# Routing weights in a mixture-of-experts block: the whole part is written to memory alone, and the first spread copy goes ahead of the bias rows

### What does this kernel compute?

```python
logits = tokens @ router_w.T
probs = softmax(logits)
rw, re = top_k(probs, 2)
rw = rw / maximum(rw.sum(-1), 1e-12)
combine = zeros((N, 8)).at[arange(N)[:, None], re].set(rw)
out = tokens
for e in range(8):
    h = gelu(tokens @ w1[e] + b1[e])
    y = h @ w2[e] + b2[e]
    out = out + combine[:, e:e + 1] * y
```

### Which lines change?

The write of `comb_parts` to memory is split in two: the whole part (row 0) is written as soon as it is there, the high and low parts (rows 1 and 2) after the low part. DVE makes the whole part ahead of the fifth product and waits for the transpose only, and ACT makes the high part behind it. The first spread copy is issued ahead of the bias copies and has no wait for the products of experts 0 and 1 any more; the bias copies get a wait for the second write.

```diff
             def rows_to_memory(it, u):
+                sp.wait_ge(parts_ready, after(it, u, PARTS, 1))
+                sp.dma_start(comb_rows[u % 2, 0], comb_parts[:, u % 2, 0, :].bitcast(F32)).then_inc(rows_out[u % 2], 16)
                 sp.wait_ge(parts_ready, after(it, u, PARTS, PARTS))
-                sp.dma_start(comb_rows[u % 2].rearrange("n r t -> r n t"), comb_parts[:, u % 2, :, :].bitcast(F32)
-                             ).then_inc(rows_out[u % 2], 16)
+                sp.dma_start(comb_rows[u % 2, 1:3].rearrange("n r t -> r n t"), comb_parts[:, u % 2, 1:3, :].bitcast(F32)
+                             ).then_inc(parts_out[u % 2], 16)
                 sp.wait_ge(rows_out[u % 2], it * 16 + (u // 2 + 1) * 16)
...
-            def bias_rows(u):
+            def bias_rows(it, u):
+                sp.wait_ge(parts_out[u % 2], it * 16 + (u // 2 + 1) * 16)
                 for row in (0, P // 2):
...
                 if span.next1:
                     rows_to_memory(it, u + 1)
-                    bias_rows(u + 1)
-                    for k in range(2):
-                        sp.wait_ge(scaled_ready, after(it, u, EXPERTS, 2 * k + 2))
-                        spread_pair(u + 1, k)
+                    spread_pair(u + 1, 0)
+                    bias_rows(it, u + 1)
+                    sp.wait_ge(scaled_ready, after(it, u, EXPERTS, 4))
+                    spread_pair(u + 1, 1)
...
             def weights_hi(it, u):
-                act.wait_ge(comb_t_filled, after(it, u, 1, 1))
+                act.wait_ge(parts_ready, after(it, u, PARTS, 1))
...
             def whole_weights(it, u):
-                dve.wait_ge(comb_hi_ready, after(it, u, 1, 1))
+                dve.wait_ge(comb_t_filled, after(it, u, 1, 1))
...
             def weights_lo(it, u):
+                dve.wait_ge(comb_hi_ready, after(it, u, 1, 1))
...
+                    if e == 4 and span.next1:
+                        whole_weights(it, u + 1)
                     dve.wait_ge(act_ready, after(it, u, EXPERTS, e + 1))
...
                     if e == 4 and span.next1:
-                        whole_weights(it, u + 1)
                         weights_lo(it, u + 1)
```

More of the change, by code:

```diff
@@ L217, in metaformer_block @@
         comb_ready, comb_t_filled, comb_hi_ready, parts_ready = sem("comb_ready"), sem("comb_t_filled"), sem("comb_hi_ready"), sem("parts_ready")
-        rows_out = [sem("rows_out_even"), sem("rows_out_odd")]
+        rows_out, parts_out = ([sem(f"{name}_out_{par}") for par in ("even", "odd")] for name in ("rows", "parts"))
         spread_in, bias_in = [sem(f"spread_in_{k}") for k in range(EXPERTS // 2)], sem("bias_in")
@@ L365, in _ @@
                 spread_pair(0, k)
-            bias_rows(0)
+            bias_rows(0, 0)
             experts(0, 0)
```

### Where does the old version spend its time?

How to read it: one execution, slowest core, us unless ns; L and a number is a source line. 1 busy time by engine, 2 the same in 40 slices (tenths; PEclk the granted TensorE clock), 3 DMA queues, 4 the chain that set the end, 5 groups by cost and what they waited for, 6 DMA issues and landing times.

```text
span 1049.9 us, 27880 instructions
## 1 busy us (share of the span) xinstructions
PE 987.6 (94%) x8961; PEld 763.9 (73%) x8961; DVE 790.9 (75%) x2194; ACT 750.8 (72%) x1379; POOL 601.4 (57%) x530
## 2 busy tenths in 40 slices
PE   3799999999999999999997899999999999999998
PEld 2577777777777777777775677777777777777776
DVE  5487787778778777877776777777778777787775
ACT  2477778777777777777776677777777777777776
POOL 5334352534435253443513678877888777887775
PEclk9799999999999999999999899999999999999999
DMA  3644445354444535445350465455554556445543
GB/s 88 147 104 111 115 96 135 96 121 100 111 120 96 134 91 121 105 105 125 92 118 2 169 190 157 148 169 187 187 152 152 171 187 188 149 155 170 187 189 115
DMA packets 68814, 140.52 MB, mean 134 GB/s; under 512 B 11760, under 2 KB 18608, under 8 KB 68784
## 3 DMA queue, kind: packets, MB, share of 16 engines
q1 hardware_dynamic: 68080, 139.94, 47.3%
q10 hardware_dynamic: 704, 0.20, 0.1%
HBM read 79.52 MB, written 9.96 MB: 85 GB/s over the span
## 4 chain that ended last, share of the span: by engine, by line
PE 54%; issue 14%; POOL 12%; DVE 7%; DMA 6%; ACT 3%; SPq 3%; DVEq 0%; POOLq 0%; ACTq 0%
PE bank L1042 8%; PE bank L1091 6%; PE bank L1044 6%; PE bank L1043 6%; PE bank L1082 6%; PE bank L1074 5%; POOL scaled_lo L470 5%; PE bank L1108 5%; PE bank L1094 5%; DMA spread<-comb_rows 4%; PE bank L1304 3%; SPq L272 3%; POOL gate_exp L463 2%; PE bank L1048 2%; POOL xn L452 2%
## 5 line engine op out<-in xcount | busy, mean ns | idle before, releaser
L470 POOL TENSOR_TENSOR scaled_lo<-scaled_h,scaled_hi 128x512 fp32r<-128x512 f32 x192 | 245.1, 1291 | 103.6 <-ACT scaled_hi L636 103.5
L648 ACT ACTIVATE bank<-bank,b_col 128x512 f32<-128x512 f32 x256 | 166.9, 652 | 67.2 <-PE bank L1044 67.0
L987 DVE TENSOR_TENSOR scaled_h<-bank,spread 128x512 f32<-128x512 f32 x192 | 132.2, 689 | 92.1 <-DMA spread<-comb_rows 43.1
L405 POOL TENSOR_TENSOR rstd<-var_eps,pow_half 128x4 f32<-128x4 f32 x32 | 32.7, 1020 | 294.0 <-DVE var_eps L715 294.0
L1042 PE MATMUL bank<-t_hi,w_hi 128*128 128x512 f32 x448 | 195.0, 435 | 5.5 <-DVE t_lo L728 2.9
L1044 PE MATMUL bank<-t_hi,w_lo 128*128 128x512 f32 x448 | 178.7, 399 | 0.0
L1043 PE MATMUL bank<-t_lo,w_hi 128*128 128x512 f32 x448 | 178.4, 398 | 0.0
L740 DVE TENSOR_REDUCE row_max<-bank 128x8 bf16<-128x1024 f32 x128 | 155.9, 1218 | 25.6 <-PE bank L1074 25.6
L548 ACT ACTIVATE prob<-bank 128x1024 f32<-128x1024 f32 x128 | 131.1, 1024 | 35.9 <-PE bank L1082 35.7
L734 DVE TENSOR_TENSOR qk_parts<-bank,qk_parts 128x512 bf16<-128x512 f32 x128 | 88.2, 689 | 78.8 <-ACT qk_parts L525 78.8
L525 ACT ACTIVATE qk_parts<-bank 128x512 bf16<-128x512 f32 x128 | 76.5, 598 | 85.4 <-PE bank L1044 81.7
(11 more groups left out here) (117 smaller groups left out, 2104.3 us busy)
## 6 DMA issues: line engine op xcount, KB each, us to landing
spread<-comb_rows SPq DMA_DIRECT2D x128, 512.0 KB, 5.7
stack<-qk_parts SPq DMA_DIRECT2D x384, 128.0 KB, 2.4
xres<-in_x_dram SPq DMA_DIRECT2D x32, 256.0 KB, 3.0
out_dram<-result SPq DMA_DIRECT2D x32, 256.0 KB, 7.2
comb_t<-comb_rows SPq DMA_DIRECT2D x64, 32.0 KB, 1.8
comb_rows<-comb_parts SPq DMA_DIRECT2D x32, 48.0 KB, 1.6
stack<-max_t SPq DMA_DIRECT2D x64, 4.0 KB
w_raw<-in_L_ffn_w_dram SPq DMA_DIRECT2D x1, 512.0 KB
```

The costliest lines, as they stand in the source:

```text
L470: nc.gpsimd.tensor_tensor(scaled_lo[:, e % RING_H, :], scaled_h[:, e % RING_H, :], scaled_hi[:, e % RING_H, :].bitcast(F32), ALU.subtract) ...
L648: nc.scalar.activation(hidden(e), hidden(e), ACT.Gelu, bias=b1_col[:, e:e + 1]).then_inc(act_ready, 1)
L987: nc.vector.tensor_tensor(scaled_by(e), hidden(e), spread[:, e, :], ALU.mult).then_inc(scaled_ready, 1)
```

### How fast was the old version?

| | before |
|---|---|
| device time, median of 3 runs | 1050.45 us (1049.75 to 1051.22) |
| the profiled execution's own time | 1051.83 us |
| its span | 1049.9 us |
| PE busy | 987.6 us (94%) |
| DVE busy | 790.9 us (75%) |
| ACT busy | 750.8 us (72%) |
| POOL busy | 601.4 us (57%) |
| spread copies: count, size, issue to landing | 128, 512 KB, 5.7 us |
| granted TensorE clock, mean | 0.99 of full speed |

### What happened to the run time?

New time over old: 0.9766, so faster.

| | before | after |
|---|---|---|
| device time, median | 1050.1 us (1049.48 to 1051.22, 4 runs) | 1025.59 us (1025.31 to 1026.09, 4 runs) |
| profiled span | 1049.9 us | 1023.5 us |
| PE busy | 987.6 us (94%) | 977.2 us (95%) |
| transpose of the next group's weights, first to last start | 575.8 to 1023.4 us | 574.6 to 998.1 us |
| mean period of a group (31 periods) | 14.44 us | 13.66 us |

The ratio is 0.9766, 95% interval 0.9749 to 0.9783: the kernel is 2.3% faster. The period is 0.78 us shorter, and 31 x 0.78 = 24.1 us of the span's 26.4 us. The rest is 1.2 us ahead of the first transpose and 1.1 us behind the last. The first period is a short one, 11.1 us before and 10.8 us after. The other 30 averaged 14.55 us before and lay between 13.86 and 14.93 us; after they averaged 13.76 us, and 29 of them lie between 13.74 and 13.77 us.

The account below looks back on a forecast made before the run. PE was taken to bound the expert half, with its 24.6 us wait for comb to be won: 30 waits x 0.75 us = 22 us off 1050.45 us, giving 1028.5 us, 8 times in 10 between 1025 and 1037 us.

Parts of the forecast that it names:

- Where the wait begins and ends: Expert half: DVE's wait for the first spread copy (43.1 us) ends as PE's wait for comb (24.6 us).
- How much earlier the copy goes: SyncE's queue: the first spread copy is issued near 808.75 instead of 810.89, 2.1 us earlier.
- gelu is the next limit: DVE's first product of a group: the copy's lead exceeds DVE's idle 1.76 us, so it starts when ACT's gelu allows.
- What brings the gain: Next group's weights: whole weights written right behind the transpose, home at 808.5, letting the spread copy go 2.1 us earlier.
- the routing chain: DVE's routing up to the transpose: put 1.3 us earlier, against a PE wait of 0.82 us a group.
- These 24.6 us are what can be won: PE's wait for comb before the transpose, expert half: 24.6 us in 30 waits, taken as all that can be won.
- A little left over: PE's wait for comb: nearly vanishes, so 0.75 us of 0.82 us is won in each of 30 waits.
- The forecast periods: Group in the expert half: about 14.65 us before, then PE's own work as the period, about 13.85 us.
- The way to the other side: Bias copies delay the second to fourth spread copies; third product waits 0.1 us a group more: 1053.5 us; slower 0.03.

### Why was the prediction right, and which of its steps were off?

**The main cause.** The kernel before was paced by a closed loop and not by PE: first product of a group on DVE, routing, transpose on PE, write of the parts to memory, first copy of the spread weights back, first product of the next group, 14.64 us in the group looked at. The first spread copy stood in SyncE's queue behind two bias copies, 0.92 us of that loop. With only the spread copy put ahead of them (and its wait for the first two products dropped, which was long met), the kernel took 1026.4 us against 1049.06 us on the same chip (ratio 0.9777), the whole gain of the change (0.9766) within what can be measured. With the full change a group takes 13.76 us behind the first period: PE's own work and a wait of PE for POOL's xn, 0.35 us in the group followed. What holds xn up was not tested.

**Where the wait begins and ends: right.** The prediction said that DVE's wait for the first copy ends as PE's wait for comb. After the change they fell together, from 43.1 to 1.3 us and from 24.6 to 1.8 us. With SyncE held back until the bias copies had landed, the first copy left 1.22 us later in each group and the loop grew by about 1.0 us; the mean period grew by 1.06 us and the kernel took 1085.9 us, 36.8 us more. So a delay there is paid in nearly every group.

**How much earlier the copy goes, and that gelu is the next limit: right in kind.** It said 2.1 us; counted from the transpose it is 2.6 us. The first product then waits for gelu, as forecast. It comes 8.42 us behind the transpose (791.80 to 800.22) instead of 9.64 us (805.65 to 815.29), 1.2 us earlier, where 1.3 us had been put down for the routing chain.

**What brings the gain: the step that missed.** The prediction worked the lead of 2.1 us out from the early write of the whole weights and gave the exchange with the bias copies no share of its own. The exchange alone, a lead of 0.92 us, brought 22.7 us, and the periods behind it are those of the full change (13.74 to 13.79 us from the third on). The further lead that the early write gives bought nothing that these runs can show. With the split write kept and the old order, the kernel took 1040.38 us against 1049.06 us, 8.7 us less; there the first copy still waits for the second write, which leaves 0.19 us sooner behind the transpose. 22.7 and 8.7 us are more than the full 24.5 us: both shorten the same loop, and below 13.76 us a group other waits take over.

**The sum: two terms mis-sized, in opposite directions.** "These 24.6 us are what can be won" took the idle row of PE, 0.82 us a group, as the price of the wait. In the group followed it was 1.30 us: the gap around the transpose went from 1.87 to 0.57 us, of which the row shows 0.94 us. The rest is at its two ends: the last matmul shows as busy for 0.40 us, where it takes 0.23 us from one start to the next when PE runs on, and the matmul behind the transpose starts 0.21 us after it and not 0.03 us. "A little left over", 0.07 us a group (0.82 - 0.75), was the other term. In fact the transpose of the tokens now waits for POOL's xn, 9.0 us in 30 waits, and gives 0.35 us back in this group. Together that is 0.95 us, less 0.04 us in the stretches between, so 0.91 us in this group and 0.78 us in the mean period, where the prediction had 0.75 us (31 x 0.78 = 24.1 us, and some 2 us more outside the 31 periods in the profiled run). So 1028.5 us was 2.9 us too high, with 1025.59 us measured; half a microsecond of that is rounding, as 30 x 0.75 is 22.5 and not 22. That the sum came so near is in part luck: in the group followed two terms were off by 0.5 and 0.3 us and partly cancelled. The forecast periods, 14.65 and then about 13.85 us, stand against 14.55 and 13.76 us, but the second was called PE's own work and holds the wait for xn.

**The way to the other side: it did not come.** The bias copies do land later, 2.7 us after issue for 1.8 us, and the other spread copies stand behind them. But the profile shows a single wait of 1.3 us for a spread copy in the whole expert half, near its start, and no wait of PE for the bias rows.

### What carries over to other kernels?

When a wait comes back in every group at the same size, follow it until the chain closes, add up the loop, and compare it with the busiest engine's own work per group: the difference is the most that any change inside the loop can bring. Before making two changes in one loop, try the cheaper alone: here it brought all that can be measured, and a new wait on POOL took over before PE's own work was reached. In a queue that issues in order, put first the copy whose reader waits first, before making its data ready earlier; here that exchange was worth 22.7 us, and the split write with the old order 8.7 us. Price a PE stall by the distance between the working matmuls on both sides of it, and not by the idle row alone.

### What did the runs show of the hardware?

- A stall of PE cost more than its idle row: the way past the transpose took 1.30 us longer for 0.94 us of idle. In the unstalled case the weights for the transpose are loaded 0.23 us ahead of it (805.34 and 805.57), in the stalled case together with it (820.28 and 820.29).
- The three sizes of small writes from SBUF to DRAM took nearly the same time: 16 KB landed in 1.4 us, 32 KB in 1.5 us, 48 KB in 1.6 us (medians). Writing the parts in two pieces cost SyncE 0.33 us more and nothing on the path. The Trainium skill (page "DMA: Bandwidth & Descriptors", section "Anatomy of one DMA — SWDGE (gpsimd) path") gives a fixed part of about 2.0 us beside the bytes, most of it the completion, for copies issued by GpSimd; these, issued by SyncE, agree in that most of their time does not go with the size, but all three lie below that figure. How much of it is the completion no run here shows.
- A wait in front of one DMA holds up those behind it in the queue: with the bias copies ahead and their wait for the second write, the whole part was written at 801.81 and its first copy back went at 805.60. The same section of the Trainium skill says that a wait is kept by the issuing sequencer before dispatch, which these rows bear out.
